# Gate stage: ScalarE's norm moved to the end of the step, counts moved to another accumulator, products regrouped

## The diff under test

ScalarE: `norm(n - 1)` goes from the middle of the step to its end, and `square(n + 2)` takes its place. The counts go from `S` to columns 408 to 447 of `Z` (for the last step they stay in `S`, at the new columns). TensorE: the residual rows of a step are multiplied in the next step, just ahead of its projection; the last tile's projection comes after the counts; `identity` comes later; `transition` of the upper half comes in one piece ahead of the four logit products, and the next step's first hidden product follows them. VectorE: `dispatch` and `top_sums` come after `sum_stats`, `best` after the sum of squares. GpSimd: `pick_sums` comes ahead of the first `repeat`.

```diff
-        zcnt = S[:, TH * NA:TH * NA + NE * (GT + 1)]
+        zcnt = lambda n: (Z if n < NG - 1 else S)[:, 3 * ZC:3 * ZC + NE * (GT + 1)]
...
# turn_statistics(m)
-                if m > 2:
-                    pe.wait_ge(s_got, m - 2)
# count(n)
                 pe.wait_ge(s_pk, n + 1)
-                pe.wait_ge(s_raw, min(n + 3, NG))
                 if n == NG - 1:
+                    pe.wait_ge(s_raw, NG)
+                elif n:
                     pe.wait_ge(s_got, n)
# residual(n, t)
                 if n and t == 0:
                     pe.wait_ge(s_z, n)
                     pe.wait_ge(s_xo, n)
+                    if n > 1:
+                        pe.wait_ge(s_got, n - 1)
# TensorE, one step (waits and conditions on n left out)
-  hidden_state(n+1, 0)
   additions(n+2, 0, 8)
-  residual(n-1, 3)
+  residual(n-1, 0..2)
   project_out(n-1, 0)
   additions(n+2, 8, 12)
-  project_out(n-1, 1..3)
+  project_out(n-1, 1..2)
   additions(n+2, 12, 16)
-  carried(n+2, 0, 4); identity(n); carried(n+2, 4, 10)
+  carried(n+2, 0, 8); residual(n-1, 3); count(n-2); project_out(n-1, 3); carried(n+2, 8, 16)
   hidden_state(n+1, 1)
-  carried(n+2, 10, 16); count(n-2)
   turn_statistics(n+1)
   w_and_u(n+3, 0)
   hidden_statistics(n+1, 0..1)
+  identity(n)
   w_and_u(n+3, 1)
...
   hidden_statistics(n+1, 2..3)
-  logits(n+1, 0..1); transition(n+3, 1, 0, 4); logits(n+1, 2..3); transition(n+3, 1, 4, 8)
-  residual(n, 0..2)
+  transition(n+3, 1)
+  logits(n+1, 0..3)
+  hidden_state(n+2, 0)
   logit_rows(n+1)
# GpSimd
+                if n:
+                    pick_sums(n - 1)
                 if n + 3 < NG:
                     repeat(n + 3, 0)
-                if n:
-                    pick_sums(n - 1)
# ScalarE
                     copy_wu(n + 3, 1)
-                if n:
-                    norm(n - 1)
+                if n + 2 < NG:
+                    square(n + 2)
                 act.wait_ge(s_o, n + 1)
                 op(o2[:], o[:], ACT.Square).then_inc(s_o2, 1)
...
                     logits(n + 1)
-                if n + 2 < NG:
-                    square(n + 2)
+                if n:
+                    norm(n - 1)
# VectorE
                     statistics(n + 1)
-                if n >= 2:
-                    dispatch(n - 2)
-                    top_sums(n - 2)
                 dve.wait_ge(s_ex, n + 1)
...
                     sum_stats(n - 1)
+                if n >= 2:
+                    dispatch(n - 2)
+                    top_sums(n - 2)
...
                     transitions(n + 3, 0)
-                if n:
-                    best(n - 1)
                 dve.wait_ge(s_o2, n + 1)
                 v.tensor_reduce(ms[:], o2[:], AX_X, ALU.add).then_inc(s_ms, 1)
                 if n:
+                    best(n - 1)
                     choose(n - 1)
```

More of the change, by code:

```diff
@@ L2047, in count @@
                 pe.wait_ge(s_pk, n + 1)
-                pe.wait_ge(s_raw, min(n + 3, NG))
                 if n == NG - 1:
+                    pe.wait_ge(s_raw, NG)
+                elif n:
                     pe.wait_ge(s_got, n)
-                mm(zcnt[:, 0:GT * NE], C["before"], c0[:, 2:].rearrange("p t e -> p (t e)"),
+                mm(zcnt(n)[:, 0:GT * NE], C["before"], c0[:, 2:].rearrange("p t e -> p (t e)"),
                    start=True, stop=False, skip_group_check=True)
-                mm(zcnt, C["ones"], c2[:].rearrange("p t e -> p (t e)"), start=False, stop=True,
+                mm(zcnt(n), C["ones"], c2[:].rearrange("p t e -> p (t e)"), start=False, stop=True,
                    skip_group_check=True).then_inc(s_cnt, 1)
@@ L2102, in _ @@
             pe.wait_ge(s_xyc[1], 2)
+            hidden_state(1, 0)
             for n in range(NG):
                 rest, prepare, ahead = n + 2 < NG, n + 3 < NG, n + 1 < NG
-                if ahead:
-                    hidden_state(n + 1, 0)
                 if rest:
@@ L2109, in _ @@
                 if n:
-                    residual(n - 1, 3)
+                    for t in range(3):
+                        residual(n - 1, t)
                     project_out(n - 1, 0)
@@ L2114, in _ @@
                 if n:
-                    for t in range(1, GT):
-                        project_out(n - 1, t)
+                    project_out(n - 1, 1)
+                    project_out(n - 1, 2)
                 if rest:
                     additions(n + 2, 12, 16)
-                    carried(n + 2, 0, 4)
-                identity(n)
+                    carried(n + 2, 0, 8)
+                if n:
+                    residual(n - 1, 3)
+                if n > 1:
+                    count(n - 2)
+                if n:
+                    project_out(n - 1, 3)
                 if rest:
-                    carried(n + 2, 4, 10)
+                    carried(n + 2, 8, 16)
                 if ahead:
                     hidden_state(n + 1, 1)
[L2125 to L2129, removed]
                     turn_statistics(n + 1)
@@ L2148, in _ @@
                     hidden_statistics(n + 1, 3)
-                    logits(n + 1, 0)
-                    logits(n + 1, 1)
                 if prepare:
-                    transition(n + 3, 1, 0, 4)
+                    transition(n + 3, 1)
                 if ahead:
[L2154 to L2159, removed]
+                    for j in range(4):
+                        logits(n + 1, j)
+                if rest:
+                    hidden_state(n + 2, 0)
                 if ahead:
                     logit_rows(n + 1)
-            residual(NG - 1, 3)
             for t in range(GT):
+                residual(NG - 1, t)
+            for t in range(3):
                 project_out(NG - 1, t)
             count(NG - 2)
+            project_out(NG - 1, 3)
             count(NG - 1)
@@ L2494, in dispatch @@
                 dve.wait_ge(s_cnt, n + 1)
-                then(v.tensor_tensor(pl[:], zcnt[:, 0:GT * NE].rearrange("p (t e) -> p t e", t=GT),
+                then(v.tensor_tensor(pl[:], zcnt(n)[:, 0:GT * NE].rearrange("p (t e) -> p t e", t=GT),
                                      run[:].unsqueeze(1).broadcast_to([P, GT, NE]), ALU.add))
-                v.tensor_tensor(run[:], run[:], zcnt[:, GT * NE:], ALU.add).then_inc(s_got, 1)
+                v.tensor_tensor(run[:], run[:], zcnt(n)[:, GT * NE:], ALU.add).then_inc(s_got, 1)
                 then(v.tensor_tensor(mine[:], c0[:, 2:], pl[:], ALU.mult))
```

## What the kernel has to compute

```python
stats = concat([_stats(t) for t in (local_short, local_long, delta_out, v_direct)], -1)
logits = gelu(concat([hs, stats], -1) @ gW1 + gb1) @ gW2 + gb2
probs = softmax(logits / exp(log_temp), -1)
probs = probs * (1 - sum(floor)) + floor
o = probs[0]*local_short + probs[1]*local_long + probs[2]*delta_out + probs[3]*v_direct
o = o + sigmoid(conv_res_logit)*local_short + alpha_id*(hs @ Wid)
o = o * rsqrt(mean(o*o) + 1e-5) * o_norm_w
x = _layernorm(x + o @ Wo)
# router of the last experts
logits = x @ gate_w + gate_b        # 8 experts, the best one is taken
```

## Baseline

| what | value |
|---|---|
| median of three runs | 1152.42 us (1146.48 to 1167.96) |
| the profiled execution | 1146.79 us, span 1144.8 us |
| TensorE matmul busy | 934.4 us, 82% of the span |
| VectorE busy | 745.4 us, 65% |
| ScalarE busy | 555.7 us, 49% |
| GpSimd busy | 450.4 us, 39% |
| steps of the gate stage | about 810 to 1031 us of the span |

### One profiled run, no edit

The page is one execution under the profiler, slowest core; times in us unless marked ns, Lnnn a source line. Parts: engine busy times, 40 slices in busy tenths (PEclk is TensorE's granted clock), DMA queues, the critical chain, the costliest instruction groups (busy, mean ns, idle before and its releaser), DMA issues. The chain is left out here.

```text
span 1144.8 us, 34218 instructions
## 1 busy us (share of the span) xinstructions
PE 934.4 (82%) x12773; PEld 656.6 (57%) x12774; DVE 745.4 (65%) x2246; ACT 555.7 (49%) x1120; POOL 450.4 (39%) x579
## 2 busy tenths in 40 slices
PE   7899898898874499999499897938898887528995
PEld 4467565566552488888344445736565553217884
DVE  3668686786645355555469886953587778754664
ACT  1466565465432245445266774243464454315663
POOL 1001414413435344444357751011135544564776
PEclk7799998898897699999699998956999998758998
DMA  2011102216201322111243425023111125011110
GB/s 88 20 39 48 48 29 58 66 28 197 57 21 39 106 60 58 54 54 54 63 114 68 88 39 163 2 105 100 44 49 58 58 60 192 10 47 46 51 55 21
DMA packets 122118, 73.15 MB, mean 64 GB/s; under 512 B 63364, under 2 KB 108522, under 8 KB 121601
## 3 DMA queue, kind: packets, MB, share of 16 engines
q1 hardware_dynamic: 113648, 57.80, 18.8%
q0 software_dynamic: 6656, 12.70, 3.2%
q10 hardware_dynamic: 1680, 0.80, 0.2%
HBM read 42.69 MB, written 27.51 MB: 61 GB/s over the span
## 5 line engine op out<-in xcount | busy, mean ns | idle before, releaser
L1154 ACT ACTIVATE bx_h<-bx_up,bx_cur 128x128 f32<-128x128 f32 x288 | 82.2, 369 | 103.9 <-PE bx_up L1125 97.7
L593 POOL DMA_INDIRECT regions_b<-a_xo,a_seat x64 | 65.8, 1028 | 169.8 <-DVE a_seat L891 152.8
L701 ACT ACTIVATE a_at<-a_scores 128x1024 f32<-128x1024 f32 x64 | 65.7, 1026 | 107.8 <-PE a_scores L463 99.9
L1083 POOL DMA_INDIRECT chosen_b<-bx_ys,bx_to x72 | 74.4, 1033 | 96.9 <-DVE bx_ys L1197 67.9
L1125 PE MATMUL bx_up<-bx_xT,bx_cur 128*128 128x128 f32 x576 | 82.3, 287 | 5.9 <-DVE bx_cur L1170 4.1
L1107 PE MATMUL bx_down<-bk_w,bx_h 128*128 x576 | 82.2, 286 | 0.6 <-ACT bx_h L1154 0.6
L1125 PEld LDWEIGHTS bx_up<-bx_xT,bx_cur 128*128 128x128 f32 x576 | 71.1, 194 | 15.6 <-DVE bx_cur L1170 10.0
L458 PE MATMUL a_scores<-a_rk,a_kx 32*128 32x128 f32 (+3 forms) x1024 | 67.3, 303 | 10.9 <-issue 6.7
L458 PEld LDWEIGHTS a_scores<-a_rk,a_kx 32*128 32x128 f32 x1024 | 49.7, 198 | 44.7 <-issue 35.1
L1107 PEld LDWEIGHTS bx_down<-bk_w,bx_h 128*128 128x128 f32 x576 | 69.7, 191 | 4.4 <-issue 1.2
L463 PE MATMUL a_scores<-a_rk,a_kx 32*128 32x32 f32 (+3 forms) x1024 | 62.2, 281 | 10.0 <-issue 9.7
(11 more groups left out here) (443 smaller groups left out, 2455.0 us busy)
## 6 DMA issues: line engine op xcount, KB each, us to landing
bx_xs<-regions_b SPq DMA_DIRECT2D x72, 65.0 KB, 1.8
bk_w<-in_b_w SPq DMA_DIRECT2D x16, 256.0 KB
space<-in_d_w SPq DMA_DIRECT2D x16, 256.0 KB, 5.1
c_part<-chosen_b SPq DMA_DIRECT2D x15, 256.0 KB
dx_xs<-regions_d SPq DMA_DIRECT2D x40, 65.0 KB, 1.9
a_xp<-in_a_xT SPq DMA_DIRECT2D x8, 256.0 KB
a_xr<-in_x SPq DMA_DIRECT2D x8, 256.0 KB
lion_values<-a_vt SPq DMA_DIRECT2D x8, 256.0 KB, 2.9
```

The lines of the kernel that those rows point to most:

```text
L593: nc.gpsimd.indirect_dma_start(route["regions"], bass.IndirectOffsetOnAxis(ap=seat[b][:, k, t:t + 1], axis=0), xo[b][k][:, t, :], None).th ...
L701: op(at[m % 2][:], S4[:, :, 0:320].rearrange("p g (q k) -> p g q k", q=2)[:, :, :, 0:P], ACT.Copy).then_inc(s_ata, 1)
L1083: nc.gpsimd.indirect_dma_start(dest, bass.IndirectOffsetOnAxis(ap=to[u][:, 0:1], axis=0), ys[u][:], None, bounds_check=dest.shape[0] - 1, ...
L1154: i = op(h[u % 2][:, f, :], BU[u % 2][:, f * P:(f + 1) * P], act_fn, bias=cur[u % 2][:, FC * P + f:FC * P + f + 1])
```

## Timing with the edit

New time over old: 1.0175, so slower.

| kernel | median us | lowest to highest | ratio to before, 95% interval |
|---|---|---|---|
| before | 1150.53 (10 runs) | 1146.48 to 1167.96 | |
| after | 1168.72 (9 runs) | 1166.24 to 1177.73 | 1.0175 [1.0148, 1.0203] |

What follows compares the result with a forecast made beforehand. The prediction took GpSimd's chain from the sum's statistics over deviations and scatter to bound steps 2 to 4. Gains of 6, 4.5 and 0.5 us make 11, so 1152.4 - 11 = 1141 us, range 1128 to 1152.

Steps and rivals of the forecast that it cites:

- The norm's wait leaves the path: Gate stage, ScalarE: with the norm last in the step, its 3.64 us wait for the shift no longer delays the gelus.
- The chain over deviations and scatter starts earlier, and each of three steps gives back 2 us: Steps 2 to 4: GpSimd's chain still bounds them but starts 1.4 us earlier and loses one copy; 6 us in all.
- VectorE's 4.5 us wait ends with GpSimd's sums, so it isn't for TensorE: Steps 2 to 4: VectorE's idle 4.5 us before its upper-half transition ends at 938.84, as GpSimd's last sum ends at 938.80.
- A step has its floor at 23.25 us since TensorE is nearly full: Gate stage: no step goes below 23.25 us, so the three long steps can give back at most about 15 us.
- Steps 5 to 7 give 1.5 us each: Gate stage, steps without a transition: there the norm's wait counts, giving 1.5 us each, 4.5 us together.
- Steps 0 and 1 give 0.5 us: Gate stage, first two steps: they are full and give 0.5 us.
- The strongest way to the other side, a late projection that delays the scatter chain, gives 1166 us: Gate stage: the projection, moved to the next step, delays the scatter chain some 2 us in each of seven steps.

## Review

### Why the prediction was wrong

The prediction was a gain of 11 us, 1141 us; the kernel became 18 us slower. The main cause is where GpSimd's scatter now falls, the four indirect DMAs that it issues in every step from step 2 on. In the new order TensorE's small products (32 rows, 64 columns) come out slowly under it, and TensorE's granted clock falls to half while they do, in steps that TensorE nearly fills. Two runs show it: with the scatters of all rows but the last issued behind the last step, the new order takes 1176.67 us and the old one 1176.70, so the 18 us between them are gone.

By steps, each from one exponential of ScalarE to the next: with the scatters taken out, the new order takes 67.4 us for steps 2 to 4 and the old one 77.8; with the scatters in them, 95.3 and 84.1. The scatters cost the new order 28.0 us there and the old one 6.3, a difference of 21.7 us. Less the 10.4 us that the new order gains without scatters, these steps lose 11.3 us. Step 1 loses 4.5 us more, step 5 8.2, and step 6 gives back 1.6: 22.4 us between one profiled execution of each kernel, 18 us between the medians. That the slow products, and not the scatter in some other way, bring the clock down is read from the order of time: in steps 2, 3 and 4 it falls 2.7, 1.2 and 3.6 us behind the point from which they come out slowly. No run slows the products without a scatter.

- **The norm's wait leaves the path** (right for what it named; what it is worth is not shown). In the gate stage ScalarE's waits for the norm's shift were eight, 38.8 us in all, and are one of 4.1 us. The new order does gain 10.4 us in steps 2 to 4 without the scatters, but no run says how much of that is this wait's. But with the norm alone moved last, the kernel took 1213.63 us, since the residual products of the next rows wait for it: TensorE idles 4.05 us at the end of step 1, and steps 2 to 4 run at a mean granted clock of 0.58 to 0.66. How the 65 us divide between these waits and the slow products under the scatter is not shown. With the residuals moved too, no step ends with that wait.
- **The chain over deviations and scatter starts earlier, and each of three steps gives back 2 us** (the step that failed). In step 3 the deviations did start 9.6 us into the step instead of 11.1, and the scatter 16.9 us instead of 19.0. The failed part is what the earlier scatter then meets: the three steps were given 6 us and lost 11.3. It was counted as one more wait of VectorE, and the durations of TensorE's work were taken as fixed. In step 3 of the new order the scatter stands over the upper transition, 64 products in one piece ahead of the logits: 6.2 us instead of 1.10. In the old one it stood over the gelus' wait, the logits, 32 of the products and the residuals. The clock falls while the products come out slowly and is at the lower level for 27.3 us; step 4 takes 37.2 us instead of 27.6. That the 64 stand in one piece is not what does it: with the upper transition split among the logits again, as in the old order, a block of 32 took 4.5 us instead of 0.65 under the scatter, and the kernel 1167.96 us. Why the same scatter leaves the clock at full in the old order is open.
- **VectorE's 4.5 us wait ends with GpSimd's sums, so it isn't for TensorE** (wrong). In the code the instruction waits for two semaphores, both TensorE's, and the one of the upper transition comes last. In step 4 of the kernel before, the matmul that raises it has its row end at 935.92 us, and the update is at 938.81, 0.03 us ahead of VectorE's start; steps 2 and 3 show the same 2.9 us. In steps 0 and 1, which have no scatter, the update comes 0.05 us or less behind the row's end. The end of GpSimd's sums falls on the same moment in steps 2 to 4, but it is not the release: with the scatters out of the old order, VectorE starts in step 3 at 910.67 us, 0.07 us behind the row's end and 1.15 us behind the end of GpSimd's last sum.
- **A step has its floor at 23.25 us since TensorE is nearly full** (missed by a little, and read too kindly). Without scatters the new order ran steps of 22.3 us. A nearly full TensorE also means that there is little idle time for a half clock to hide in; the prediction had no term for the clock.
- **Steps 5 to 7 give 1.5 us each** (wrong for step 5, about right for step 6, 1.6 us; what stands behind it, step 7 included, gave 0.7). In step 5 the change put the square of the branches ahead of the mixed square and of two gelus, and the delta rows that it reads are issued behind 18 loads of expert weights. ScalarE stood still for 13.2 us and VectorE for 10.7; the step took 33.1 us instead of 24.9, and 34.2 with the scatters taken out, so this loss is not the scatter's. With the square put back alone, the step took 27.7 us, but the median, 1169.91 us, shows no gain: other steps were longer in that execution, and an effect of up to 4 us can't be told from these runs.
- **Steps 0 and 1 give 0.5 us** (wrong for step 1: 4.5 us longer). It has no scatter. Its granted clock is 0.75, in the new order with and without scatters in the later steps; with the upper transition split among the logits again, it is 1.00 and the step takes 22.2 us. So here the unbroken piece does cost. By what it brings the clock down is open: in the 13 us ahead of the fall the rows show TensorE idle for 0.34 us only.
- **The strongest way to the other side, a late projection that delays the scatter chain, gives 1166 us**: the time is near the measured one, 1168.72 us, but by luck, as the reason is not the one found. The chain starts earlier in step 3, 9.6 us into it instead of 11.1, and later, 12.1 us into the step, only in step 4, where TensorE is already at half clock.

Of the clock, the Trainium skill, "TensorE: Matmul & The Clock Gate", section "HAM oscillation — how this bites in real kernels", says that a kernel whose matmuls come in bursts with waits between them starts each next burst with the clock at half. The trace agrees in part. With the norm moved alone the clock falls at 860.2 us, 0.3 us behind a wait of TensorE of 4.05 us. But the next fall there, at 897.8, comes ahead of the next wait, and in step 1 of the kernel after the clock falls to half with no such wait; there the measurement decides.

### What to carry to other kernels

Where one engine nearly fills its steps at full clock, look at what other engines do during its finely cut work before reordering: here the new order is 3.5 us a step faster in steps 2 to 4 without the scatter, and 3.8 us a step slower with it. Try a part of a change with what it depends on; the norm moved last without the residual products cost 65 us. Read what a wait is for from the semaphore in the code, and not from an event that happens to end at the same time or from a releaser that the profile only infers.

### What the runs showed of the hardware

- While GpSimd issued four indirect DMAs (4.9 us), TensorE's products of 32x64 came out slowly, in two different blocks of the program. Of the 64 of an unbroken block the last 12 to 18 came in groups of one to seven, most of them 0.75 us apart (6.2 us for the upper transition in step 3 of the kernel after; 51 of 64 at full rate and the rest from 874.42 on for `w_and_u` in step 2 with the square and the split put back). Of a block of 32 with logits ahead of it, ten came at their rate, seven in groups of one to three, and the last 15 together (4.5 us instead of 0.65, in step 2 with the upper transition split among the logits). With no scatter there, 64 took 1.10 us.
- The semaphore behind such products can come late: 2.9 us behind the row's end in steps 2 to 4 of the kernel before, where the rows show the block of 32 at its rate, against 0.05 us or less without a scatter. The ends of matmul rows are modelled by the profile, so the update is the better witness.
- The loads of the next branches, on another queue, partly fall into the same time, but are not needed for it. With the norm moved alone, 22 of 32 products came out slowly from 894 to 898 us, while the loads' queue moved 0.01 MB; and with the scatters at the end 64 products ran beside the loads in 1.10 us. What in the issue of indirect DMAs holds TensorE up is open.
- VectorE's operations were not held up in this time, where the rows allow the comparison: in step 3 of the kernel after, three small ones on the router's logits (912.88 to 913.52 us) fell into GpSimd's first indirect DMA and took 0.18 to 0.19 us each, as they do with no scatter there. The Trainium skill, "Trainium Architecture — The Big Picture", section "What this means for kernel authors", names VectorE and GpSimd as the only pair of engines that contend for SBUF on the engines' side. Here it was TensorE that slowed down, and these operations of VectorE did not; whether TensorE's slowing has to do with SBUF is not shown.
- What half a clock costs in a full step: in steps 2 to 4 with the norm moved alone (granted clock 0.58 to 0.66), TensorE's busy time was 34.8 to 38.0 us for work that takes 23.8 to 25.6 us at full clock in the kernel before, and the steps took 42.1 to 44.2 us instead of 27.6 to 28.8.
